# Moving the second normalising of two chunks from the middle of a routing to behind it

**Trace summary.** One profiled execution on the slowest core, in us unless ns is written; L12 is line 12 of the kernel. 1 busy time (PEld: TensorE's weight loads), 2 busy tenths in 40 slices (PEclk: granted clock), 3 DMA queues, 4 the chain that ended last, 5 costly groups with the idle time before them and its releaser, 6 DMA issues.

```text
span 2917.5 us, 51327 instructions
## 1 busy us (share of the span) xinstructions
PE 2819.3 (97%) x17542; PEld 1582.3 (54%) x17542; DVE 2317.5 (79%) x2612; ACT 1468.5 (50%) x1844; POOL 2409.6 (83%) x1201
## 2 busy tenths in 40 slices
PE   6978999889999999999999999999999999999998
PEld 6434555445555555555555555555555555555554
DVE  7546777788888878888888888888888888888885
ACT  1556777754444444444444444444444444444443
POOL 2743444468999999999999999999999999999996
PEclk8989999989999999999999999999999999999999
DMA  9677666650202020202020202020202121111100
GB/s 361 257 266 233 233 235 236 220 151 19 64 19 64 19 64 22 64 24 65 19 65 19 64 19 65 19 64 19 65 19 64 30 54 33 52 40 43 48 12 24
DMA packets 132640, 252.17 MB, mean 86 GB/s; under 512 B 17145, under 2 KB 71289, under 8 KB 126722
## 3 DMA queue, kind: packets, MB, share of 16 engines
q1 hardware_dynamic: 123906, 221.29, 24.0%
q0 software_dynamic: 6144, 16.79, 1.8%
q10 hardware_dynamic: 2304, 10.49, 0.9%
HBM read 131.05 MB, written 117.44 MB: 85 GB/s over the span
## 4 chain that ended last, share of the span: by engine, by line
PE 77%; ACT 1%; DVE 1%; issue 1%; POOL 0%; ACTq 0%; POOLq 0%
PE s_bank L1004 30%; PE s_bank L985 25%; PE a_bank L969 8%; PE s_bank L991 8%; PE s_bank L1041 4%; PE s_bank L1016 2%; DVE maxes L1102 1%; ACT probs L1077 1%; ACT acc L1083 1%; PE s_bank L1029 0%; DVE acc L1180 0%; POOL sums L1236 0%; DVE acc L1169 0%; DVE s_bank L1123 0%; DVE l_turned L1116 0%
## 5 line engine op out<-in xcount | busy, mean ns | idle before, releaser
L1236 POOL TENSOR_TENSOR sums<-sums,probs 128x1024 f32<-128x1024 f32 x699 | 1774.1, 2538 | 66.1 <-ACT probs L1077 0.3
L1102 DVE TENSOR_REDUCE maxes<-a_bank 128x2 f32<-128x1024 f32 x1024 | 1201.4, 1226 | 137.7 <-PE a_bank L969 137.0
L1077 ACT ACTIVATE probs<-s_bank 128x1024 f32<-128x1024 f32 x1024 | 1050.4, 1027 | 219.6 <-PE s_bank L991 115.1
L1004 PE MATMUL s_bank<-probs,v_sb 128*64 128x512 f32 x4096 | 925.1, 594 | 0.3 <-ACT probs L1077 0.3
L1004 PEld LDWEIGHTS s_bank<-probs,v_sb 128*64 128x64 f32 x4096 | 286.3, 137 | 508.9 <-issue 478.4
L1087 ACT ACTIVATE o_raw<-s_bank 128x512 f32<-128x512 f32 x64 | 38.3, 599 | 1000.3 <-PE s_bank L1004 1000.3
L991 PE MATMUL s_bank<-row_max,ones_row 64*128 64x512 f32 x2048 | 404.3, 389 | 0.0
L784 POOL TENSOR_TENSOR by_sin<-turned,sin_sb 128x512 f32<-128x512 f32 x128 | 163.0, 1274 | 247.2 <-ACT turned L728 247.2
L985 PE MATMUL s_bank<-q_hl,k_first 64*128 64x512 f32 x2304 | 338.3, 398 | 1.5 <-ACT o_raw L1087 1.4
L985 PE MATMUL s_bank<-q_hl,k_second 64*128 64x512 f32 x2304 | 337.1, 397 | 2.0 <-ACT probs L1077 1.9
L985 PEld LDWEIGHTS s_bank<-q_hl,k_second 64*128 64x128 f32 x2304 | 192.2, 184 | 86.9 <-ACT probs L1077 63.7
(11 more groups left out here) (127 smaller groups left out, 2870.8 us busy)
## 6 DMA issues: line engine op xcount, KB each, us to landing
qk_scratch<-hi SPq DMA_DIRECT2D x128, 256.0 KB, 2.2
qk_scratch<-lo SPq DMA_DIRECT2D x128, 256.0 KB, 2.1
q_hl<-qk_scratch SPq DMA_DIRECT2D x192, 128.0 KB, 2.6
v_scratch<-v_half SPq DMA_DIRECT2D x16, 1024.0 KB, 4.0
k_first<-qk_scratch SPq DMA_DIRECT2D x32, 512.0 KB, 8.5
v_sb<-v_scratch SPq DMA_DIRECT2D x64, 256.0 KB, 11.1
k_second<-qk_scratch SPq DMA_DIRECT2D x32, 512.0 KB, 8.7
slot_rows<-zeros ACTq DMA_DIRECT2D x16, 640.0 KB, 11.0
```

The costliest lines, as they stand in the source:

```text
L1004: mm = nc.tensor.matmul(own(c, 0)[DH * u:DH * (u + 1), 0, :], v_sb[w][:, u, s, :], probs[:, 2 * s + u, :], start=(s == 0), stop=(s == KT - 1))
L1077: nc.scalar.activation(probs[:, 2 * s:2 * s + 2, :], own(c, s)[:, :, :], ACT.Exp, scale=SCALE).then_inc(exp_done, 1)
L1102: nc.vector.tensor_reduce(maxes[:, :, s // 4, s % 4:s % 4 + 1], a_bank[s % 2][:, :, :], AX.X, ALU.max).then_inc(max_done, 1)
L1236: nc.gpsimd.tensor_tensor(total[:, :, :], probs[:, 0:2, :] if n == 1 else total[:, :, :], term, ALU.add).then_inc(add_done, 1)
```

**Timings so far.**

| what | us |
|---|---|
| median of 3 runs (lowest, highest) | 2922.19 (2922.06, 2922.58) |
| the profiled execution's own time | 2919.65 |
| its span in the trace | 2917.5 |
| PE, DVE, ACT, POOL busy in the span | 2819.3, 2317.5, 1468.5, 2409.6 |
| first scatter starts, last scatter starts | 78.92, 165.40 |
| first matmul of the stage that follows | 171.96 |
| VectorE, a chunk's second normalising (4 instructions) | 1.38 |
| VectorE, a chunk's scale and shift (2 instructions) | 1.52 |
| TensorE, turning a chunk: in the routing, later | 1.95, 1.04 |
| TensorE, router logits of a chunk, most of them | 3.43 |
| granted TensorE clock, 40 to 60 us, 60 to 80 us, 80 to 100 us | 0.74, 0.75, 1.00 |

**Reference program.**

```python
xn = _layernorm(x)                       # x: (2, 2048, 256)
x = x + attn(xn) + ffn(xn)

def attn(x):                             # 16 heads of 64
    h = (x - mu) * rsqrt(var + LN_EPS) * ln_scale + ln_bias
    c_q, c_kv = h @ w_down_q.T, h @ w_down_kv.T      # latents, 128 wide
    q, k, v = c_q @ w_up_q.T, c_kv @ w_up_k.T, c_kv @ w_up_v.T
    q, k = rope(q), rope(k)
    return softmax(q k^T / 8) v @ w_out.T + x

def ffn(x):                              # 16 experts
    logits = x @ router_w
    top_vals, top_idx = top_k(logits, 2)
    weights = softmax(top_vals)
    return sum over the two of weights * (silu(x @ gate) * (x @ up)) @ down
```

**Patch.** The statistics, the normalising, the turning and the scale and shift of chunks 0 and 1 are taken out of the routing's loop. They stand behind `give_slots` on VectorE and behind `count_choices` on TensorE. The latents of chunk 0, one part of which stood ahead of `count_choices`, follow them. On GpSimd the powers (one over the root of the variance) of chunks 0 and 1 become one, which stands behind the first two scatters; the powers of the other two batches move from before scatters 4 and 14 to before scatters 8 and 16.

```diff
-    AHEAD_OF_ROUTE = 2
-    BATCHES = [(2, 4), (4, 8)]
-    SCATTERS_BEFORE = [4, 14]
+    BATCHES = [(0, 2), (2, 4), (4, 8)]
+    SCATTERS_BEFORE = [2, 8, 16]
...
             def normalise2(n):
-                if n < AHEAD_OF_ROUTE:
-                    dve.wait_ge(rstd2_set, n + 1)
-                else:
-                    dve.wait_ge(rstd2_set, AHEAD_OF_ROUTE + 1 + [low <= n < high for low, high in BATCHES].index(True))
+                dve.wait_ge(rstd2_set, 1 + [low <= n < high for low, high in BATCHES].index(True))
...
                 if n > 1:
                     pick(n - 2)
-                if n == 2:
-                    statistics2(0)
-                if n == 3:
-                    normalise2(0)
-                if n == 4:
-                    statistics2(1)
-                if n == 5:
-                    scale_and_shift(0)
-                if n == 6:
-                    normalise2(1)
             pick(CHUNKS - 2)
-            scale_and_shift(1)
             pick(CHUNKS - 1)
             end = give_slots()
+            statistics2(0)
+            statistics2(1)
+            normalise2(0)
+            normalise2(1)
+            scale_and_shift(0)
             statistics2(2)
             statistics2(3)
+            scale_and_shift(1)
             name_experts(end)
...
             sum_choices(0)
-            power2(0, 1)
             power1(4)
             sum_choices(1)
             power1(5)
             sum_choices(2)
-            power2(1, 2)
             power1(6)
...
                 if n > 0:
                     router_logits(n - 1)
-                if n == 4:
-                    turn2(0)
-                if n == 7:
-                    turn2(1)
             router_logits(CHUNKS - 1)
+            count_choices()
+            turn2(0)
+            turn2(1)
             latents(0, 0)
-            count_choices()
             pe.wait_ge(routed_out, CHUNKS)
             latents(0, 1)
             values(0)
```

**Effect.** New time over old: 1.0042, so close to no change.

| what | before | after |
|---|---|---|
| median of 6 runs each, us | 2920.59 | 2932.81 |
| lowest and highest, us | 2914.03, 2922.58 | 2931.02, 2936.10 |
| ratio, 95% interval | 1 | 1.0042 (1.0033 to 1.0052) |
| profiled execution: span, us | 2917.5 | 2934.0 |
| `slots` written, us | 78.42 | 71.03 |

The change costs 0.42%, 12.2 us between the medians; the interval of the ratio allows 9.6 to 15.2 us, since the six times before are 8.6 us apart. In the traces the first stage ends 12.07 us later (184.03 − 171.96), which accounts for the cost as far as the times can tell. The profiled execution after the change was the slowest of its six and spent some 4 us more in the long stages behind; that part is left out.

The account below looks back on a forecast made before the run. TensorE's chain of latents and values was taken to end the first stage: 10.6 us later, plus 1 to 2 for the low clock, less 1 to 3 of slack, about 10 us more: 2,932 us, between 2,926.5 and 2,936.5.

Parts of the forecast that it names:

- TensorE's delay: First stage, TensorE behind the slots: latents of chunk 0 at about 80.3 us, chunk 1 at 91.2, values 10.6 us later.
- The earlier slots: End of the routing: first step of the slots at about 63 us instead of 71.93, so slots 9 us earlier.
- the low clock: TensorE after idling some 12 us: its first matmuls run at the low clock, 1 to 2 us more.
- The slack: End of the first stage: scatters ended 3.8 us behind the values before; 1 to 3 us taken off the delay.
- The scatters: GpSimd, first stage: start at about 70 us instead of 78.92, end some 6 us earlier than 166.4 despite one more power.

**Why the prediction was right, and where it was right by luck.**

**The main cause.** The change took the values of chunk 0 from TensorE's list at the moment when VectorE hands out the slots. TensorE stood for 13.89 us, the latents of chunk 1 began 13.5 us later (94.09 against 80.60 us), and all the values behind them were late by as much. The stage ended 12.07 us later, the time rose from 2920.59 to 2932.81 us. With the move made for chunk 1 alone, so that TensorE kept chunk 0's values for that stretch, the wait was 3.18 us, the latents of chunk 1 began only 2.3 us later than before (82.91 us), the next stage 1.13 us later, and the ratio was 1.0003 (0.9994 to 1.0013).

**Two chains carried the delay.** The next stage waits for the last store of the values and for the last scatter. With GpSimd's standstill removed by placing its power for chunks 4 to 7 before scatter 28 instead of 16, the values alone put the next stage 9.43 us later. In the changed kernel it was 12.07 us; the other 2.6 us come from the scatters, which ended last there: SyncE's last wait was for them, and it was 7.32 us from the last copy to the next stage instead of 4.39. A standstill of 10.49 us put into the kernel before, with TensorE's part left as it was, made the next stage 8.70 us later, so the scatters can delay it by themselves; the two delays overlap and do not add up. They were late because TensorE's delay held VectorE (10.79 us at the scale and shift of chunk 2), VectorE's statistics held GpSimd's power (15.12 us), and 48 scatters stood behind that power. With the statistics put ahead of that scale and shift the standstill was 2.80 us.

**The earlier slots: right way, 1.5 us short.** I had their first step at 63 us, 9 us earlier; it came at 64.53 us, 7.4 us earlier. The counting matmuls took 4.1 us from the first start to the last end (60.39 to 64.50) where the kernel before had 2.4 us (69.47 to 71.89). Before, the latents of chunk 0 ran ahead of them; that this is why they were faster is not shown.

**TensorE's delay: right, undersized.** I put the latents of chunk 1 at 91.2 us; they came at 94.09. From the slots to the first latents it took 11.2 us (10.6 forecast), and chunk 0 took 11.9 us (10.9 forecast) since its first matmuls ran at the low clock: 3.15 us for four that take 1.88 otherwise. I had 10.6 us plus 1 to 2 for the low clock; the delay was 13.5 us.

**The slack: right idea, undersized.** I took off 1 to 3 us. From the last copy to the next stage is 4.4 us where the values end last (three runs, 4.37 to 4.39), and it was 8.72 us before the change (163.24 to 171.96). So the slack was 4.33 us. In the run without a standstill the last copy ended at 177.00 us, 13.76 us later than before the change; 13.76 − 4.33 gives its delay of 9.43 us.

**The scatters: wrong.** "One more power on GpSimd, about 2 us, and a short wait ahead of it leave their end some 6 us earlier" is the step that failed. Their last start came 10.9 us later (176.29 against 165.40 us). I had kept the 87 us of scattering as a fixed block and only looked at the new power; I never asked when the inputs of the third power would be ready, although the same text had TensorE 10 us late and VectorE's list waits for TensorE ahead of those statistics. So 2,932 us was right as a sum of a delay and a slack that were both too small, and with the scatters, which I had early and out of the way, 2.6 us late behind it. The level also fits better than the change does: I added 10 us to 2,922.19, while the median before over six runs is 2920.59 and the measured cost 12.2 us. That part of the agreement is luck. Had the scatters kept their lead, the changed kernel would have cost some 9.4 us, still inside the range.

**What to carry to other kernels.**

When work is moved behind a serial stretch of one engine, ask what the other engines' lists hold during that stretch: here one chunk of values kept aside was worth about 11 us at the start of the next chunk's latents (82.91 against 94.09 us). Then follow the delay through every in-order list that waits on the late engine, and check each wait that had been just met before, since one late producer can hold an engine that shares no data with it. A difference below the spread of the times can still be read from a trace, best as the distance between the end of a chain and the start of the next stage, since the start itself can move by over 1 us from trace to trace.

**What was unexpected of the hardware.**

**The clock column and the matmuls disagree in the first stage.** In the kernel after, turnings took 1.97 us for eight in the routing and 1.04 us later, and router logits 3.43 us in both kernels. The windows view (window, length, busy us of PE, PEld, DVE, ACT and POOL with counts, granted clock, DMA share, GB/s) of the kernel before, and then of the kernel after:

```profile
50.00:56.00 6.00, 5.15 (x25) 5.15 (x26) 5.39 (x29) 1.20 (x2) 1.90 (x5) 0.50 1.02 425
```

```profile
50.00:56.00 6.00, 5.59 (x28) 5.51 (x26) 3.05 (x27) 1.20 (x2) 0.88 (x4) 1.00 1.01 423
78.00:80.00 2.00, 1.61 (x8) 1.57 (x8) 2.00 (x6) 0.00 (x0) 1.39 (x3) 0.50 0.18 70
84.00:86.00 2.00, 2.00 (x5) 0.85 (x4) 1.93 (x9) 0.58 (x2) 1.47 (x2) 0.81 0.29 115
86.00:88.00 2.00, 2.00 (x6) 0.95 (x5) 1.97 (x3) 0.74 (x4) 1.80 (x2) 1.00 0.00 0
```

For the same work at the same speed the column says 0.50 (1.2 GHz) in one trace and 1.00 (2.4 GHz) in the other. The duration of a known matmul is the better witness in this stretch. After the standstill the column follows in this trace: 0.50 at 78 to 80 us, when TensorE starts again, and 1.00 from 86 us on. It does not always. In the run with the power placed later it reads 1.00 there:

```profile
78.00:80.00 2.00, 1.48 (x7) 1.48 (x8) 2.00 (x7) 0.00 (x0) 1.39 (x3) 1.00 0.18 70
```

Yet the 16 turnings behind the standstill took 4.05 us in both traces, twice the 1.04 us for eight.

**The stretch at the low clock is not the same each time.** The first four latent matmuls behind the standstill took 3.15 us in the changed kernel, 2.66 us with the power placed later and 2.10 us with the statistics moved, though TensorE's list up to there is the same in all three. This explains most of the difference between the last copies of the changed kernel and of the run with the statistics moved (176.71 and 175.54 us): the latents of chunk 1 started at 94.09 and 93.00 us. It does not explain the 177.00 us with the power placed later, where they started at 93.74 us; there TensorE lost 0.46 us more at 119.05 us, waiting for rows that had waited for that power. The Trainium skill, page "TensorE: Matmul & The Clock Gate", Part 1, says that TensorE starts at 1.2 GHz after idling and that the number of matmuls at this clock varies from run to run. These traces agree with the second (3.15, 2.66 and 2.10 us). They do not test the first: ahead of the standstill TensorE ran at the slow rate as well, with 1.98 us for the last two 128x512 matmuls of the counting against 1.10 us in the kernel before.

**The clearing of `slot_rows` is nearly a limit.** SyncE may load the tile numbers only when the routing is through and memory is cleared. In the kernel after the load was issued at 68.47 us, though the last logits were read at 58.01 us: the clearing landed that late, with the DMA share at 1.01 to 1.04 up to 64 us. The first scatter waits for the same clearing and started at 71.53 us, 3 us behind. By this trace a routing that ended still sooner could have gained the scatters some 3 us more and no more than that.
